# Half of layer 3 and the second-to-last state sum placed after the last second-layer pass

**Profiler page.** One profiled execution on the slowest core, in us unless ns is written; L12 is line 12 of the kernel. 1 busy time (PEld: TensorE's weight loads), 2 busy tenths in 40 slices (PEclk: granted clock), 3 DMA queues, 4 the chain that ended last, 5 costly groups with the idle time before them and its releaser, 6 DMA issues.

```text
span 92.4 us, 1716 instructions; the slowest of 8 cores (92.1 to 92.4 us)
## 1 busy us (share of the span) xinstructions
PE 86.8 (94%) x538; PEld 66.3 (72%) x538; DVE 67.4 (73%) x216; ACT 50.3 (54%) x159; POOL 64.1 (69%) x74
## 2 busy tenths in 40 slices
PE   5978999999999999999999999999999999999760
PEld 5953554554888888888887887887888787878550
DVE  5349946873488997997986995995971869998111
ACT  3540387700884785586487489289280748830210
POOL 1288899999059889588688678869955292889000
PEclk9999999999999999999999999999999999999999
DMA  1999999999981000000000000000000000000000
GB/s 38 185 200 275 297 323 302 372 311 318 347 309 49 4 0 0 4 14 0 0 4 7 0 0 0 0 0 4 0 0 7 0 0 7 0 4 0 7 14 7
DMA packets 3521, 7.88 MB, mean 85 GB/s; under 512 B 682, under 2 KB 1130, under 8 KB 3384
## 3 DMA queue, kind: packets, MB, share of 16 engines
q1 hardware_dynamic: 3460, 7.69, 27.6%
q10 hardware_dynamic: 52, 0.08, 0.2%
HBM read 7.67 MB, written 0.10 MB: 84 GB/s over the span
## 4 chain that ended last, share of the span: by engine, by line
PE 73%; POOL 11%; DVE 5%; DMA 3%; issue 3%; ACT 2%; POOLq 1%; DVEq 0%; ACTq 0%
PE vbank L294 8%; PE vbank L296 8%; PE vbank L295 8%; PE sbank L292 7%; PE sbank L291 7%; PE sbank L290 7%; PE Sbank L264 7%; PE l1bank L264 6%; PE l1bank L332 5%; POOL prod L570 4%; DMA xrow<-xrows 3%; DVE acc L505 3%; PE Sbank L312 2%; POOL sel L601 2%; POOL sel L599 2%
## 5 line engine op out<-in xcount | busy, mean ns | idle before, releaser
L505 DVE SCALAR_TENSOR_TENSOR acc<-vbank,xcol,acc 128x128 f32<-128x128 f32 x168 | 46.0, 344 | 8.0 <-PE vbank L296 7.8
L408 ACT ACTIVATE prod<-sbank,xcol 128x128 f32<-128x128 f32 x128 | 36.2, 369 | 19.3 <-PE sbank L292 19.0
L570 POOL TENSOR_TENSOR prod<-prod,prod 128x512 f32<-128x512 f32 x24 | 30.9, 1289 | 9.0 <-ACT prod L408 6.7
L294 PE MATMUL vbank<-w1h,x1l 128*128 128x512 f32 (+1 forms) x37 | 15.8, 428 | 0.0
L296 PE MATMUL vbank<-w1l,x1h 128*128 128x512 f32 (+1 forms) x37 | 14.1, 381 | 0.0
L295 PE MATMUL vbank<-w1h,x1h 128*128 128x512 f32 (+1 forms) x37 | 14.1, 380 | 0.0
L560 POOL TENSOR_TENSOR w1l<-w1raw,w1h 128x512 fp32r<-128x512 f32 (+1 forms) x10 | 12.1, 1249 | 0.3 <-ACT w1h L364 0.3
L290 PE MATMUL sbank<-w1h,x1h 128*128 128x512 f32 x29 | 11.7, 405 | 0.0
L292 PE MATMUL sbank<-w1h,x1l 128*128 128x512 f32 x29 | 11.4, 394 | 0.0
L291 PE MATMUL sbank<-w1l,x1h 128*128 128x512 f32 x29 | 11.4, 392 | 0.0
L583 POOL TENSOR_TENSOR prod<-prod,acc 128x256 f32<-128x256 f32 x7 | 5.2, 738 | 6.3 <-DVE acc L505 6.3
(11 more groups left out here) (62 smaller groups left out, 113.2 us busy)
## 6 DMA issues: line engine op xcount, KB each, us to landing
w1raw<-w SPq DMA_DIRECT2D x9, 256.0 KB, 8.2
w2raw<-w SPq DMA_DIRECT2D x4, 512.0 KB, 13.9
xd<-xdiag SPq DMA_DIRECT2D x1, 1280.0 KB, 11.8
w0pair<-w SPq DMA_DIRECT2D x3, 256.0 KB, 6.8
w2raw<-w SPq DMA_DIRECT2D x1, 448.0 KB, 15.8
w1raw<-w SPq DMA_DIRECT2D x1, 192.0 KB, 8.9
xcol<-xcols SPq DMA_DIRECT2D x1, 156.0 KB, 8.5
w0pair<-w SPq DMA_DIRECT2D x1, 128.0 KB, 2.9
```

What stands on the lines that cost most here:

```text
L294: pe.matmul(out, l, wh, start=True, stop=False)
L408: op = act.activation(out[:, e * M:(e + 1) * M], sbank[k % RING][:, e * M:(e + 1) * M], ACT.Copy, scale=xcol[:, j * F + f + e:j * F + f + ...
L505: op = dve.scalar_tensor_tensor(a, src, x, a, ALU.mult, ALU.add)
L570: pool.tensor_tensor(p[:, :], o[:, :], p[:, :], ALU.add).then_inc(adds_done[j], 1)
```

**Starting point.**

| what | value |
|---|---|
| time, median of 3 runs | 94.22 us (94.17 to 94.52) |
| the profiled execution's own time | 94.21 us |
| its span on the slowest core | 92.4 us (cores 92.1 to 92.4) |
| TensorE matmul busy | 86.8 us, 94% of the span |
| VectorE busy | 67.4 us, 73% |
| ScalarE busy | 50.3 us, 54% |
| GpSimd busy | 64.1 us, 69% |
| granted TensorE clock, by core | 0.995 to 1.000 |
| chain that ended last | PE 73%, POOL 11%, DVE 5% |

**Task.**

```python
x0 = inputs                      # (512, 39, 16)
xk = inputs
for W in filters:                # (39*39, 128), (128*39, 128), (128*39, 128)
    z = einsum('bfd,bgd->bfgd', x0, xk).reshape(b, f * g, d)
    cur = einsum('bpd,pm->bmd', z, W)
    outs.append(cur)
    xk = cur
y = concatenate(outs, axis=1).sum(-1)    # (512, 384)
```

**Patch.** The first half of layer 3 moves from tile 6's step 2, and tile 6's state sum from tile 7's step 6, to the place between the last second-layer step and tile 7's state sum. The 40 matmuls on zeros there go. Half 1 of layer 3 writes another PSUM bank (`vbank[0]`), so it no longer waits until VectorE has added up half 0. ScalarE's store of tile 6's S and its copy of half 0 now follow all its scaling work; VectorE's three additions of half 0 follow its last fold.

```diff
--- before.py
+++ after.py
@@ -59,7 +59,7 @@
 V_OPS = [sum(PIECES[i][1] for _, i in V_STEPS[:k]) for k in range(len(V_STEPS) + 1)]
 RING = 3
 W2_LOADS = [(i, min(i + 2, NG)) for i in range(0, NG, 2)]
-WARM, WARM_LAST, WARM_COLS = 40, 40, 128
+WARM, WARM_COLS = 40, 128
 
 
 SHIFTED = [(0, t) for t in range(-1, PT)] + [(1, t) for t in range(-1, PT)]
@@ -70,12 +70,10 @@
 X_PARTS = [(0, SEL + N // 2), (SEL + N // 2, SEL + N)]
 X1L_AT = {(1, 1): 1}
 Y1_AT = {(2, 1): 1}
-SUM_AT = {(j + 1, 6): j for j in range(TILES - 1)}
-STORE_AT = {(j + 1, 9): j for j in range(TILES - 1)}
+SUM_AT = {(j + 1, 6): j for j in range(TILES - 2)}
+STORE_AT = {(j + 1, 9): j for j in range(TILES - 2)}
 QUADS = 4
 BH = B // 2
-Y3_AT = (6, 2)
-Y3_SUM_AT = (6, 6)
 
 ADDS = [[(g, g - 1) for g in range(1, len(groups))] for groups in S_OF]
 A_TILES = [j for j in range(TILES) if "a" in KINDS[j]]
@@ -138,7 +136,7 @@
         Sbank = ps("Sbank")
 
         Sbanks = [[l1bank if j in (0, 2) else Sbank, sbank[1]] for j in range(TILES)]
-        y3bank = l1bank
+        y3bank = [l1bank, vbank[0]]
         l1out = [l1bank[:, :], Sbank[:, :]]
         shift_banks = [vbank[0], sbank[0], vbank[1], sbank[1], vbank[2], sbank[2]]
 
@@ -321,15 +319,13 @@
 
                 for part in range(len(W2_LOADS)):
                     pe.wait_ge(w2_loaded[part], 16)
-                if half:
-                    pe.wait_ge(y3_summed, QUADS - 1)
                 for f in range(F):
                     if half == 0 and f == 0:
                         pe.wait_ge(S_stored, TILES // 2)
                     if half == 1 and f in [f0 for f0, _ in S_PARTS[-1]]:
                         pe.wait_ge(S_stored, TILES + [f0 for f0, _ in S_PARTS[-1]].index(f))
                     quad = f % QUADS
-                    mm = pe.matmul(y3bank[BH * quad:BH * (quad + 1), 0:M], S[:, f, half * BH:(half + 1) * BH],
+                    mm = pe.matmul(y3bank[half][BH * quad:BH * (quad + 1), 0:M], S[:, f, half * BH:(half + 1) * BH],
                                    w2raw[:, cols(f, 1)], start=(f < QUADS), stop=(f >= F - QUADS))
                 mm.then_inc(y3_full, 1)
 
@@ -347,13 +343,11 @@
                 scores(j, i)
                 if (j, i) in SUM_AT:
                     sum_d(SUM_AT[j, i])
-                if (j, i) == Y3_AT:
-                    fields_to_y3(0)
-
+
+            sum_d(TILES - 2)
+            fields_to_y3(0)
             pe.wait_ge(s_done, len(S_STEPS))
-            keep_warm(sbank[0], WARM_LAST)
             sum_d(TILES - 1)
-
             fields_to_y3(1)
 
         @block.scalar
@@ -382,7 +376,7 @@
 
             def first_y3(half):
                 act.wait_ge(y3_full, half + 1)
-                act.activation(y3s[:, half, :], y3bank[0:BH, 0:M], ACT.Copy).then_inc(y3_first, 1)
+                act.activation(y3s[:, half, :], y3bank[half][0:BH, 0:M], ACT.Copy).then_inc(y3_first, 1)
 
             def wait_until_free(j, g):
 
@@ -437,8 +431,8 @@
                     scale(j, i)
                 if (j, i) in STORE_AT:
                     store_S(STORE_AT[j, i])
-                if (j, i) == Y3_SUM_AT:
-                    first_y3(0)
+            store_S(TILES - 2)
+            first_y3(0)
             store_S(TILES - 1)
             first_y3(1)
 
@@ -475,7 +469,7 @@
                         dve.wait_ge(y3_first, half + 1)
                     else:
                         dve.wait_ge(y3_summed, half * (QUADS - 1) + quad - 1)
-                    dve.tensor_tensor(y3s[:, half, :], y3bank[BH * quad:BH * (quad + 1), 0:M], y3s[:, half, :],
+                    dve.tensor_tensor(y3s[:, half, :], y3bank[half][BH * quad:BH * (quad + 1), 0:M], y3s[:, half, :],
                                       ALU.add).then_inc(y3_summed, 1)
 
             def scale_and_sum(j, i):
@@ -541,9 +535,8 @@
                     rest_x1(X1L_AT[j, i])
                 if (j, i) in Y1_AT:
                     sum_y1(Y1_AT[j, i])
-                if (j, i) == Y3_SUM_AT:
-                    sum_y3(0)
             fold_last()
+            sum_y3(0)
             sum_y3(1)
 
         @block.gpsimd
```

**Predicted.** TensorE was taken to set the pace through tile 5 and feed VectorE again in tile 7; moving 2.85 us into its hole brings VectorE's end 2.8 us earlier: 94.2 - 2.8 = 91.4 us, range 90.9 to 92.1.

**Effect.** The edit saved 3.5% of the run time.

The changed kernel took 90.98 us (median of 4 runs, 90.93 to 91.02) beside 94.19 us for the kernel before: a ratio of 0.9651, 95% interval 0.9635 to 0.9666, 3.2 us less. The profiled span on the slowest core fell from 92.4 to 89.2 us. This stretch takes 25.86 us before (64.42 to 90.28) and 22.70 us after (64.63 to 87.33), and 3.16 us of the gain lie in it. In either kernel the eight cores agree on its length within 0.05 us, so that differences of less than 0.1 us can be read.

The account below looks back on a forecast made before the run.

Parts of the forecast that it names:

- The main cause: Tile 6, layer 3's first half: 2.31 us of TensorE between two steps, to move into the hole before the last state.
- Where TensorE paces: Tile 6's closing operations, 3.62 us late on VectorE, could come 3.6 us earlier; TensorE-fed tile 7 limits its end to 2.8.
- The opposite case: Tiles 6 and 7 held by VectorE and GpSimd alone: last state stays at 85.9 us, kernel 94.7 us; slower 0.02.
- The nearest rival: Tile 6: half 0's copy and additions cost most of the 3.2 us; moved alone, 91.0 to 91.8 us; no chance given.
- The hole: TensorE from about 82.9 us to the last state at 85.90: about 3.0 us wide, takes 2.85 us of moved work.
- The term that was left out: End of tile 7: GpSimd's last sum should move by more than VectorE's 2.8 us; no size given.
- A term of the right sum for the wrong reason: Tile 7: 0.54 us of state sum taken out of TensorE, counted within the 2.85 us moved.
- Half 1 follows unchanged: After the last state: the last state sum and half 1 follow unchanged, half 0's additions run beside them.

**Why the prediction was right.**

- **The main cause** of the fall from 94.19 to 90.98 us: half 0 of layer 3, 2.31 us of TensorE, stood in a stretch that TensorE paces and went into a hole in which TensorE had waited for the last state and run matmuls on zeros. Both sides are shown by a run. With half 0 cut to 8 of its 78 matmuls in the old place (35 of 39 fields left out), about 2.07 us less, the kernel before took 92.23 us instead of 94.19. With the same cut in the new place the end moved by under 0.1 us on the six cores that kept a full clock to the end. The same matmuls cost 1.96 us in one place and almost nothing in the other.
- **Where TensorE paces.** The prediction said that VectorE's eleven closing operations of tile 6, 3.6 us late against the 7.27 us rhythm of the tiles, could return to it, to about 72.05 us on the trace, and that TensorE would then hold VectorE up in tile 7. They came at 71.99 (before 75.67), 3.68 us earlier, and VectorE gave 0.82 us of that back in three waits for TensorE in tile 7 (0.43, 0.16 and 0.23 us), as forecast.
- **The opposite case,** that tiles 6 and 7 were held by VectorE and GpSimd alone, would have left the last state at 85.9 us; it is complete at 82.63. The nearest rival, that ScalarE's copy and VectorE's additions of half 0 in tile 6 cost the time, was run by itself: with these alone moved to the end the kernel took 93.68 us, 0.51 us less, a sixth of the gain. Moving them brought tile 6's closing operations forward by 1.1 us and with them GpSimd, but the end of VectorE's scaling stayed where it was, since TensorE then holds VectorE up in tile 7.
- **The hole.** It was read as 3.0 us wide for 2.85 us of work that "ends about when the last state is ready". The matmuls on zeros in it had cost nothing: they ended 0.57 us before the last state was complete (85.33 and 85.90). In the trace after, the work ends at about 82.8 us and the state at 82.63; tile 7's state sum starts 0.13 us after the state, before 0.06. So 0.07 us were lost there. Half 1 starts 0.85 us after the state sum in both kernels.
- **The term that was left out.** Forecast were 2.8 us less, 91.4 us; measured were 3.2 us, 90.98 us. VectorE's last scaling ends 84.84 - 81.97 = 2.87 us earlier, the forecast's 2.8. But VectorE had then waited 0.45 us for GpSimd's last sum q; the prediction said that GpSimd would move by more than VectorE and left this wait out of the sum. GpSimd's q is now done at 81.87 us, 0.5 us ahead of its use, and the step from the end of scaling to the last addition shrank from 0.77 to 0.37 us: 0.40 us more. 2.87 + 0.40 - 0.07 = 3.20, the measured gain. The measured time lies only 0.08 us above the lower end of the range, 90.9 us; with these 0.40 us in it the sum would have been 91.0.
- **A term of the right sum for the wrong reason.** The prediction counted tile 6's state sum, 0.54 us, as TensorE time taken from the paced stretch. With it put back into tile 7, the changed kernel took only 0.15 us more from tile 5's closing operations to its last store: after step 6 of tile 7 VectorE has work in hand, and most of those 0.54 us pass unseen.
- **A part that it did not price.** "Half 1 follows unchanged" holds because of the second PSUM bank. With one bank for both halves TensorE waits 0.69 us for VectorE's additions of half 0, and the end comes 0.63 us later.
- **Whether the parts add up.** Half 0 cut to 8 matmuls in its old place brought 1.96 us; the 8 that stayed still held VectorE up by 0.61 us in tile 6; the copy and the additions moved late brought 0.51 us; the state sum is worth 0.15 us. Together these are 3.23 us beside 3.21 measured. That the 0.61 us would reach the end in full, as the other 1.94 of half 0's 2.55 us did, is an estimate: no run here took half 0 out of tile 6 whole and left all else in place.

**What to carry to other kernels.**

Price a piece of work by the place it stands in, not by its length: look for the stretch where its engine paces the others and for the hole where the same engine waits, and move what has no near consumer from the first into the second. The Trainium skill has the general form of this ("Perfetto Trace Analysis", section Optimization Strategy: where the most-contended engine changes over time, performance may be improved by interleaving those regimes); this trace agrees, with 3.2 us gained and 2.85 us of TensorE moved out of a TensorE-paced stretch to where TensorE waited for VectorE and GpSimd. When a stage moves forward, write down every wait on its way to the end, also the small last one (here 0.45 us for GpSimd), and give moved work a buffer of its own if its consumer now runs at the same time as its successor (here 0.63 us).

**What the runs showed of the hardware.**

With half 0 cut to 8 matmuls in its new place TensorE idled for 1.85 us ahead of the last state sum; on two of eight cores of the profiled execution the granted clock then fell to 0.50 (1.2 GHz), and half 1 took 3.46 and 4.05 us, while on the other six, after the same idle time, it took 2.49. The Trainium skill ("TensorE: Matmul & The Clock Gate", section Part 1: The HAM clock gate) says that activity releases the throttle and that an idle TensorE falls back to half rate; the two cores agree with that, and the other six did not fall. With all 78 matmuls in the hole every core kept a mean clock of 0.995 or more. Whether the matmuls on zeros had been needed for that is not shown: no run left them out of the kernel before.

The chain of waits of the kernel after (start us, us, what) puts the moved half's whole 2.31 us on the path, since TensorE ends it at 82.83 us, 0.20 us after the last state:

```profile
80.52 2.31 PE l1bank L328 x78
```

Taking 70 of its 78 matmuls away, about 2.07 us, brought under 0.1 us. A chain names what ended last, not how far behind the next one is.
